# Softmax sums of an attention kernel on one core: bias tables built on ScalarE, pair adds dealt 3 to VectorE and 8 to GpSimd

**Trace summary.** One profiled execution on the slowest core, in us unless ns is written; L12 is line 12 of the kernel. 1 busy time (PEld: TensorE's weight loads), 2 busy tenths in 40 slices (PEclk: granted clock), 3 DMA queues, 4 the chain that ended last, 5 costly groups with the idle time before them and its releaser, 6 DMA issues.

```text
span 3777.7 us, 61463 instructions
## 1 busy us (share of the span) xinstructions
PE 3286.5 (87%) x21128; PEld 1988.5 (53%) x21128; DVE 2713.9 (72%) x3643; ACT 1443.2 (38%) x1563; POOL 1988.3 (53%) x713
## 2 busy tenths in 40 slices
PE   4999769988998899889988998899889988999766
PEld 4888635544555455545544555455545554555455
DVE  6222287788778887888788778887888788878433
ACT  2222234444444444444444444444444444444210
POOL 0000255576557665765576557655766576655421
PEclk9999889999999999999999999999999999999888
DMA  6665610202020202020202020202020202010898
GB/s 223 167 166 163 163 25 23 57 22 51 24 59 20 56 24 57 22 56 24 57 22 56 24 57 22 56 24 57 22 56 24 57 22 54 23 47 23 194 272 222
DMA packets 276188, 263.85 MB, mean 70 GB/s; under 512 B 173265, under 2 KB 175185, under 8 KB 274833
## 3 DMA queue, kind: packets, MB, share of 16 engines
q1 hardware_dynamic: 275856, 259.64, 25.5%
HBM read 158.11 MB, written 101.25 MB: 69 GB/s over the span
## 4 chain that ended last, share of the span: by engine, by line
PE 63%; issue 17%; DVE 15%; POOL 2%; ACT 1%; DMA 1%; DVEq 1%; SPq 0%; POOLq 0%; ACTq 0%
PE ps L646 23%; PE ps L564 10%; PE ps L582 9%; DVE junk L1029 8%; PE ps L616 8%; PE ps L620 5%; PE ps L627 5%; DVE acc_d L1052 3%; DVE rows L1012 3%; PE ps L656 2%; POOL o_raw L915 1%; ACT pT L768 1%; PE ps L618 1%; DMA v_stage<-in_w_qkv 1%; PE ps L703 0%
## 5 line engine op out<-in xcount | busy, mean ns | idle before, releaser
L1029 DVE CUSTOM_DVE_ANT_0 junk<-ps,bias 128x1024 bf16<-128x1024 f32 x1152 | 1408.3, 1223 | 580.1 <-PE ps L582 570.8
L768 ACT ACTIVATE pT<-ps 128x1024 f32<-128x1024 f32 x1152 | 1116.9, 1022 | 1451.2 <-PE ps L627 1446.8
L862 POOL TENSOR_TENSOR acc_p<-acc_p,pT 128x1024 f32<-128x1024 f32 x384 | 1079.4, 2811 | 495.2 <-ACT pT L768 478.9
L646 PE MATMUL ps<-pT,v_sb 128*64 128x512 f32 x4608 | 1148.5, 620 | 0.0
L627 PE MATMUL ps<-q_rows,rows 63*128 63x256 f32 x4608 | 916.4, 279 | 0.0
L618 PE MATMUL ps<-q_hi,k_st 64*128 64x512 f32 x2304 | 909.9, 395 | 0.0
L616 PE MATMUL ps<-q_hi,k_st 64*128 64x512 f32 x2304 | 907.0, 394 | 0.2
L620 PE MATMUL ps<-q_rows,k_st 64*128 64x512 f32 x2304 | 903.7, 392 | 0.0
L627 PEld LDWEIGHTS ps<-q_rows,rows 63*128 63x128 f32 x4608 | 864.4, 188 | 40.3
L582 PE MATMUL ps<-k_max,q_hi 64*128 64x512 f32 x2304 | 553.8, 472 | 349.3 <-DVE maxes L1029 323.3
L1052 DVE TENSOR_TENSOR acc_d<-acc_d,pT 128x1024 f32<-128x1024 f32 x384 | 765.8, 1994 | 14.1 <-ACT pT L768 11.7
(11 more groups left out here) (71 smaller groups left out, 2559.6 us busy)
## 6 DMA issues: line engine op xcount, KB each, us to landing
q_scratch<-qk_stage SPq DMA_DIRECT2D x96, 256.0 KB, 3.7
k_scratch<-qk_stage SPq DMA_DIRECT2D x96, 256.0 KB, 3.2
q_hi<-q_scratch SPq DMA_DIRECT2D x192, 128.0 KB, 2.8
k_st<-k_scratch SPq DMA_DIRECT2D x48, 512.0 KB, 3.8
o_scratch<-o_stage SPq DMA_DIRECT2D x96, 256.0 KB, 2.1
o_in<-o_scratch SPq DMA_DIRECT2D x96, 256.0 KB, 12.7
x_sb<-in_xT SPq DMA_DIRECT2D x8, 1536.0 KB, 10.2
v_scratch<-v_stage SPq DMA_DIRECT2D x48, 256.0 KB, 2.6
```

The costliest lines, as they stand in the source:

```text
L646: mm = nc.tensor.matmul(ps_o[half * D:(half + 1) * D, :], v_sb[:, j, :], pT[:, s % PT, half, :], start=(s == 0), stop=(s == NP - 1))
L768: nc.scalar.activation(pT[:, s % PT], ps[:, bank:bank + 2, :], ACT.Exp).then_inc(exp_done, 1)
L862: nc.gpsimd.tensor_tensor(acc_p[:], src, pT[:, s % PT], ALU.add).then_inc(pool_added, 1)
L1029: nc.vector.tensor_tensor_reduce(out=junk[:, c, :], in0=banks.rearrange("p a n -> p (a n)"), in1=bias[:, cb, c, row:row + KU], scale=1.0, ...
```

**Old kernel.**

| | before |
|---|---|
| time, median of 3 runs (lowest, highest) | 3791.69 us (3790.97, 3810.47) |
| the profiled execution's own time | 3779.48 us |
| its span in the profile | 3777.7 us, 61463 instructions |
| TensorE matmuls busy | 3286.5 us (87%) |
| VectorE busy | 2713.9 us (72%) |
| ScalarE busy | 1443.2 us (38%) |
| GpSimd busy | 1988.3 us (53%) |
| chain that ended last | PE 63%, issue 17%, VectorE 15%, GpSimd 2%, ScalarE 1% |
| granted TensorE clock, mean | 0.97 |

**Task.**

```python
def _L0_conv_ref(x, w_qkv, w_out, rel_row_tab, rel_col_tab):
    b, h, w, d = x.shape
    s = h * w
    qkv = x.reshape(b, s, d) @ w_qkv
    q, k, v = ...  # each (b, heads, s, 64)
    attn = jnp.einsum('bhqd,bhkd->bhqk', q, k) * HEAD_DIM ** (-0.5)
    attn = attn + (rel_row_tab[rel_row] + rel_col_tab[rel_col])  # (heads, s, s), for both images
    attn = jax.nn.softmax(attn, axis=-1)
    out = jnp.einsum('bhqk,bhkd->bhqd', attn, v)
    return jnp.transpose(out, (0, 2, 1, 3)).reshape(b, s, d) @ w_out

return x + _L0_conv_ref(_gn(x), w_qkv, w_out, rel_row_tab, rel_col_tab)
```

**Modification.** GpSimd builds only the first six bias blocks of the program; all the others are built by ScalarE, one column of 120 elements per instruction, three or four after the two exponentials of a batch. VectorE adds pairs 2, 4, 6 and 8 of a group (three instructions), GpSimd the eight others (seven instructions) and merges as before. There are eight `pT` buffers, numbered on across groups, instead of six. `key_sums` puts the four blocks of 128 queries into four column tiles of 32, both halves summed in PSUM, and runs a batch later (`SUM_BATCH` 3); its copy and its store shrink from 512 columns to 128 and from two transfers to one, and VectorE's add of the two halves at the end is gone.

```diff
-PT = 6
+PT = 8
-BIAS_BUILDS = {
-    (0, 1): (2, 0, 0), (1, 1): (2, 1, 0), (2, 1): (2, 2, 0),
-    (7, 1): (0, 0, 1), (8, 1): (0, 1, 1), (9, 1): (0, 2, 1),
-    (9, 3): (1, 0, 1), (10, 1): (1, 1, 1), (11, 1): (1, 2, 1),
-}
+BIAS_BUILDS = {0: ((7, 0), 4, 1), 1: ((9, 0), 3, 1), 2: ((0, 0), 4, 0)}
+BIAS_COLS = NCB * CB
-SUM_BATCH = 2
+SUM_BATCH = 3
+DVE_STEPS = (2, 4, 6, 8)
+POOL_STEPS = tuple(s for s in range(NP) if s not in DVE_STEPS)
+def bias_columns(gg, k):
+    for cb, (at, per, ahead) in BIAS_BUILDS.items():
+        n = (gg * NK + k - at[0] * NK - at[1]) * per
+        for i in range(max(n, 0), min(n + per, BIAS_COLS) if n >= 0 else 0):
+            yield cb, i // CB, i % CB, ahead
+def pair_buffer(gg, s):
+    return (NP * gg + s) % PT
...
             def key_sums(h, gg):
...
                 for half in range(2):
-                    mm = nc.tensor.matmul(ps_x[half * D:(half + 1) * D, :], ones[:], acc[:, half, :],
-                                          start=True, stop=True)
+                    for t in range(GT):
+                        mm = nc.tensor.matmul(ps_x[t * 32:(t + 1) * 32, :], ones[:],
+                                              acc[:, half, t * 128:(t + 1) * 128], start=(half == 0),
+                                              stop=(half == 1))
...
+            def bias_column(h, cb, kb, j):
+                nc.scalar.activation(
+                    bias[:, cb, kb, :].rearrange("p (u j) -> p u j", j=CB)[:, :, j], row_t[:], ACT.Identity,
+                    bias=col_t[:, cb, kb, j:j + 1]).then_inc(bias_ready, 1)
...
                         exp(h, gg, 2 * k + 1)
                         if k == 0 and not (first and gg == 0):
                             stage_o(h, gg - 1)
+                        for cb, kb, j, ahead in bias_columns(gg, k):
+                            if not (ahead and last):
+                                if kb == 0 and j == 0:
+                                    wait(act, unit_maxed, NU * (HG * h + BIAS_USED[cb]))
+                                    act.wait_ge(bias_in, 32 * (h + ahead + 1))
+                                bias_column(h + ahead, cb, kb, j)
...
             def head(h, first, last):   # GpSimd
                 for gg in range(HG):
                     for k in range(NK):
+                        for n in range(2 * k - 2, 2 * k):
+                            if n in POOL_STEPS[1:]:
+                                add_pair(h, gg, n)
+                            elif n < 0 and not (first and gg == 0) and NP + n in POOL_STEPS:
+                                add_pair(h, gg - 1, NP + n)
                         if k == 0 and not (first and gg == 0):
-                            add_pair(h, gg - 1, NP - 1)
                             merge(h, gg - 1)
-                        if k >= 2:
-                            add_pair(h, gg, 2 * k - 1)
-                        if (gg, k) in BIAS_BUILDS:
-                            cb, kb, ahead = BIAS_BUILDS[gg, k]
-                            if not (ahead and last):
-                                wait(pool, unit_maxed, NU * (HG * h + BIAS_USED[cb, ahead]))
-                                build_bias(h + ahead, cb, kb)
...
             def head(h, first, last):   # VectorE
...
                                 max_unit(h, gl, u, ps_max)
-                            if i == 1 and k >= 2:
+                            if i == 1 and 2 * k - 2 in DVE_STEPS[1:]:
                                 add_pair(h, gg, 2 * k - 2)
-                            elif i == 1 and k == 0 and not (first and gg == 0):
-                                add_pair(h, gg - 1, NP - 2)
```

More of the change, by code:

```diff
@@ L71, with adds_through @@
 FIRST_ROWS = 3
-BIAS_BUILDS = {
[3 rows of a table removed]
-}
-BIAS_USED = {(2, 0): 0, (0, 1): 8, (1, 1): 10}
+BIAS_BUILDS = {0: ((7, 0), 4, 1), 1: ((9, 0), 3, 1), 2: ((0, 0), 4, 0)}
+BIAS_USED = {0: 8, 1: 10, 2: 0}
+BIAS_COLS = NCB * CB
 ROWS_USED = {0: (8, 0), 1: (10, 0), 2: (11, 4), 3: (0, 0), 4: (0, 0)}
-SUM_BATCH = 2
+SUM_BATCH = 3
 OUT_BANK, SUM_BANK, MAX_BANK = 6, 7, 4
+DVE_STEPS = (2, 4, 6, 8)
+POOL_STEPS = tuple(s for s in range(NP) if s not in DVE_STEPS)
+DVE_ADDS, POOL_ADDS = len(DVE_STEPS) - 1, len(POOL_STEPS) - 1
 def batch_after(gg, k, n):
     return divmod(gg * NK + k + n, NK)
+def bias_columns(gg, k):
[5 more added lines that the diff above has]
+    return (NP * gg + s) % PT
+def adds_through(steps, s):
+    return max(steps.index(s), 1)
 def attention_kernel(nc, xT, w_qkv, w_out, row_win, col_win, row_rows, col_rows, col_less, neg_lo,
@@ L101, in attention_kernel @@
         o_dram = nc.dram_tensor("o_scratch", [NIT, 2, D, S + 16], F32).ap()
-        sum_dram = nc.dram_tensor("sum_scratch", [B, 2, HEADS, S], F32).ap()
+        sum_dram = nc.dram_tensor("sum_scratch", [B, HEADS, S], F32).ap()
         inv_dram = nc.dram_tensor("inv_scratch", [B, HEADS, S], F32).ap()
@@ L133, in attention_kernel @@
             o_stage = sb("o_stage", [128, GQ], F32, two)
-            sum_stage = sb("sum_stage", [128, GQ], F32, two)
-            ones = sb("ones", [128, D], F32, two)
+            sum_stage = sb("sum_stage", [128, 128], F32, two)
+            ones = sb("ones", [128, 32], F32, two)
             row_t = sb("row_t", [128, UR], F32, two)
@@ L143, in attention_kernel @@
             neg_max = sb("neg_max", [128, 2, GT], F32R, two)
-            sums_in = sb("sums_in", [128, B, 2, IW], F32, two)
+            sums_in = sb("sums_in", [128, B, IW], F32, two)
             inv_t = sb("inv_t", [128, B, IW], F32, two)
@@ L165, in attention_kernel @@
         ps_o = ps[:, OUT_BANK, :]
-        ps_x = ps[:, SUM_BANK, :]
+        ps_x = ps[:, SUM_BANK, 0:128]
         ps_max = ps[:, MAX_BANK:MAX_BANK + 2, :]
@@ L219, in attention_kernel @@
         sums_back = sem("sums_back")
-        sums_added = sem("sums_added")
         inv_ready = sem("inv_ready")
@@ L373, in store_sums @@
                 b, g, head = gg // NG % B, gg % NG, h + gg // HG
-                for half in range(2):
-                    sp.dma_start(sum_dram[b, half, bass.ds(head, 1), g * GQ:(g + 1) * GQ],
-                                 sum_stage[half * D:half * D + 1, :]).then_inc(sum_stored, 16)
+                sp.dma_start(sum_dram[b, bass.ds(head, 1), g * GQ:(g + 1) * GQ].rearrange("o (t n) -> (o t) n", n=128),
+                             sum_stage[0:128:32, :]).then_inc(sum_stored, 16)
             def load_sums(b, groups):
-                sp.wait_ge(sum_stored, 32 * groups)
-                sp.dma_start(sums_in[:, b], sum_dram[b].rearrange("l h s -> l (h s)").rearrange(
-                    "l (p n) -> p l n", n=IW)).then_inc(sums_back, 16)
+                sp.wait_ge(sum_stored, 16 * groups)
+                sp.dma_start(sums_in[:, b], sum_dram[b].rearrange("h s -> (h s)").rearrange("(p n) -> p n", n=IW)
+                             ).then_inc(sums_back, 16)
             def store_inv(b):
@@ L453, in head @@
                     if gg == 4 and not last:
-                        sp.wait_ge(bias_ready, NCB * NCB * (h + 1))
+                        sp.wait_ge(bias_ready, NCB * BIAS_COLS * (h + 1))
                         load_bias_tables(h + 1)
@@ L646, in products @@
                     mm = nc.tensor.matmul(ps_o[half * D:(half + 1) * D, :], v_sb[:, j, :],
-                                          pT[:, s % PT, half, :], start=(s == 0), stop=(s == NP - 1))
+                                          pT[:, pair_buffer(at, s), half, :], start=(s == 0), stop=(s == NP - 1))
                 mm.then_inc(pair_used, 1)
@@ L753, in pair_free @@
             def pair_free(h, gg, s):
-                G, s = (HG * h + gg, s - PT) if s >= PT else (HG * h + gg - 1, s - PT + NP)
+                G, old = (HG * h + gg, s - PT) if s >= PT else (HG * h + gg - 1, s - PT + NP)
                 if isinstance(G, int) and G < 0:
                     return
-                act.wait_ge(pair_used, NP * G + s + 1)
-                if s % 2 == 0:
-                    act.wait_ge(dve_added, (NP // 2 - 1) * G + max(s // 2, 1))
+                act.wait_ge(pair_used, NP * G + old + 1)
+                if old in DVE_STEPS:
+                    act.wait_ge(dve_added, DVE_ADDS * G + adds_through(DVE_STEPS, old))
                 else:
-                    act.wait_ge(pool_added, (NP // 2 - 1) * G + max(s // 2, 1))
+                    act.wait_ge(pool_added, POOL_ADDS * G + adds_through(POOL_STEPS, old))
             def exp(h, gg, s):
@@ L767, in exp @@
                 bank = 2 * (s % 2)
-                nc.scalar.activation(pT[:, s % PT], ps[:, bank:bank + 2, :], ACT.Exp).then_inc(exp_done, 1)
+                nc.scalar.activation(pT[:, pair_buffer(gg, s)], ps[:, bank:bank + 2, :], ACT.Exp
+                                     ).then_inc(exp_done, 1)
+            def bias_column(h, cb, kb, j):
+                nc.scalar.activation(
+                    bias[:, cb, kb, :].rearrange("p (u j) -> p u j", j=CB)[:, :, j], row_t[:], ACT.Identity,
```

(51 more changed lines are left out.)

**Predicted.** TensorE was taken to set the attention stage's pace, with gaps that come from VectorE. Savings of 180 + 40 = 220 us led from 3791.69 to about 3570 us, range 3470 to 3670 us.

**Effect.** Run time went up by 2.3%.

The changed kernel took 3878.8 us (median of 4; 3871.94 to 3888.36) against 3793.68 us before: ratio 1.0233, 95% interval [1.0177, 1.0289]. It is slower by 2.3%, about 85 us, where 220 us less was forecast.

The account below looks back on a forecast made before the run.

Parts of the forecast that it names:

- `key_sums`: On TensorE's own path, 0.86 us per group; four tiles side by side should halve that: 96 times 0.43, about 40 us.
- two adds of five and the builds carry a bit over half of the 323 us: 180 us: Attention stage: taking two VectorE adds per group and most GpSimd bias builds away saves 180 us of TensorE's 323 us wait.
- GpSimd's two more adds: Counted against the gain: GpSimd gets two more adds per group, about 2.4 us each, so remaining VectorE adds meet one more often.
- The rival named: GpSimd nearly always at work, VectorE's three adds each wait 2.1 us, ScalarE's columns delay some exponentials: about 3830 us; chance 0.04.
- Turns, as such: VectorE's and GpSimd's adds seem to share a way to memory: an add of 1.22 us alone took 3.31 us.
- ScalarE's columns: Three or four per batch, about 0.3 us each, fit between the exponentials with ScalarE 38% busy; nothing charged.

**Why the prediction was wrong.**

**The main cause.** The new deal of the adds made the kernel slower. With the deal alone undone, the changed kernel took 3760.0 us instead of 3878.8 us, 119 us less, and so 0.8% less than the kernel before the change. VectorE's operations on SBUF alone and GpSimd's additions take turns for whole instructions, and TensorE waits when VectorE comes late with the maxima. With GpSimd's seven pair adds cut to a quarter of their columns and all else kept (one run), VectorE's adds of pairs 6 and 8 fell from 2.75 to 1.47 us, TensorE's wait for the maxima from 409 to 115 us, and the kernel to 3492 us.

**The step that failed: "two adds of five and the builds carry a bit over half of the 323 us: 180 us".** The prediction shared TensorE's wait of 323 us out by the number of VectorE's adds. In the trace before, the five adds of a group wait very unequally: by place they take 1.22, 1.52, 1.77, 2.22 and 2.83 us, and 1.22 us is an add alone. The change removed those of 1.22 and 1.52 us. The batch (a sixth of a group) behind the latter already had its undisturbed 4.42 us, so taking that add away could give nothing; the one behind the former shrank by 0.21 us, from 4.74 to 4.53 us. The bias builds carried little too: with the adds dealt as before and the builds still gone from GpSimd, the wait was 307 us, 16 us less, with all the rest of the change in place. In the changed kernel the wait did not fall; it rose to 409 us.

**The other half of that step: GpSimd's two more adds were named and weighed too lightly.** They come at the end of a group, where GpSimd now runs pair adds and the merge nearly unbroken. There VectorE has its last pair's add (1.77 us before, 2.58 us after) and, in some groups, its finishing steps for the row tables (the row parts), which the prediction did not look at: 152 of them went from 0.81 to 1.74 us each, and the first batch of those groups from about 6.1 us to between 8.9 and 10.0 us. In four groups with no row part near, that batch still grew by about 1.2 us, behind the longer add alone. With the row parts moved two batches on, to where VectorE has no add, the changed kernel took 3759.9 us; how much of that came from the parts and how much from the adds, which changed as well, is open.

**The rival named was right in kind.** It had GpSimd nearly always at work and each of VectorE's three remaining adds waiting its full 2.1 us, "about 3830 us", and was given 4%. GpSimd was busy 66% of the attention stage, and the three adds took 1.82, 2.86 and 2.58 us, so they waited 0.6 to 1.6 us each. The measured 3879 us still lies beyond it. Two things that it left out were there: the row parts, and the clock. After some stands TensorE's granted clock fell to 0.50, and eight records took 2.74 instead of 1.94 us; over the attention stage it went from 0.99 to 0.96. What each of the two cost was not separated. With the deal undone the clock was no more than 0.97, and that kernel was faster all the same.

**Turns, as such, were right.** The prediction read them from one meeting, an add of 1.22 us that took 3.31 us. Who starts first goes first: with VectorE's add put ahead of a 0.16 us reduction, that add, one per group, fell from 2.86 to 1.77 us in the mean, and the kernel took 3724 us instead of 3878.8 us. A max unit, which takes one input from PSUM, kept 1.22 us throughout. The Trainium skill ("SBUF — State Buffer", section "Who interferes with whom") says that an operation of VectorE with two SBUF inputs contends with one of GpSimd that reads SBUF, and that the issue order decides who blocks. The trace agrees, with 3.30 us for an add that began 0.17 us after GpSimd's of 2.39 us.

**`key_sums`: right in kind, somewhat smaller.** The prediction had its 0.86 us per group halved, 40 us in all. The chain after shows its sixteen records:

```profile
1529.80 0.57 PE ps L675 x16
```

0.86 us became 0.57 us, not 0.43 us: 96 times 0.29 is 28 us of the 40 us forecast. That is about the 31 us that the change gains with the deal undone.

**ScalarE's columns: twice the price, and no large harm.** The prediction had 0.3 us for each column and charged nothing. ScalarE's timeline after:

```profile
1517.30 2.40 ACT L792 ACTIVATE bias<-row_t,col_t 128x120 bf16<-128x120 f32 x4
```

Four took 2.40 us, 0.60 us each, and ScalarE's busy time rose by 556 us. Yet with the tables back on GpSimd the changed kernel took 3848 us, still 1.5% more than the kernel before; whether the move to ScalarE costs some 30 us net isn't settled, since the two intervals overlap.

**What to carry to other kernels.**

Where two engines take turns for a resource, moving work from one to the other doesn't shorten the queue: ask which of the instructions waited, and take that one; the mean duration hides it, a table by place in the loop shows it. Here the moved adds were the ones that hardly waited, and the engine that took them over holds the resource twice as long for each (2.39 against 1.22 us). Before moving work, try the order: putting VectorE's add, the short holder, ahead of a 0.16 us instruction was worth 155 us.

**What the runs showed of the hardware that was not expected.**

A ScalarE activation over 120 elements per partition, from float32 to every sixteenth element of a bfloat16 tile, with a bias per partition, came every 0.60 us (2.40 us for four); the record of one is 0.97 us. A copy of 512 contiguous float32 elements per partition out of PSUM has a shorter record, 0.60 us, in the same kernel:

```profile
L800 ACT ACTIVATE o_stage<-ps 128x512 f32<-128x512 f32 x96 | 57.5, 599 | 266.5 <-PE ps L664 266.5
```

What makes the column slow (the stride, the bias, the type, the source) wasn't tried.
